# AdaLN block on one core: the first norm of a batch made tile by tile during the batch ahead of it

**Profiler page.** How to read it: one execution, slowest core, us unless ns; L and a number is a source line. 1 busy time by engine, 2 the same in 40 slices (tenths; PEclk the granted TensorE clock), 3 DMA queues, 4 the chain that set the end, 5 groups by cost and what they waited for, 6 DMA issues and landing times.

```text
span 2906.0 us, 41541 instructions
## 1 busy us (share of the span) xinstructions
PE 2682.2 (92%) x12889; PEld 2164.7 (74%) x12889; DVE 1818.2 (63%) x4070; ACT 1336.4 (46%) x2729; POOL 838.3 (29%) x364
## 2 busy tenths in 40 slices
PE   5799999998799999998799999998799999998999
PEld 3477877776587788776677778776588877786777
DVE  3466666667866666666866666667866666667443
ACT  3244444455444444445444444444444444446331
POOL 2133323330333333331333333231233333332212
PEclk8799999999899999999899999999999999999999
DMA  7522222222322222222322222222222222214211
GB/s 284 198 73 72 65 68 69 66 71 70 119 72 72 72 66 70 66 68 80 105 72 72 72 72 65 66 71 87 94 73 72 72 72 72 72 58 175 87 66 58
DMA packets 140549, 245.32 MB, mean 84 GB/s; under 512 B 7440, under 2 KB 74320, under 8 KB 139216
## 3 DMA queue, kind: packets, MB, share of 16 engines
q1 hardware_dynamic: 133520, 219.49, 22.9%
q10 hardware_dynamic: 6976, 25.20, 2.3%
HBM read 227.86 MB, written 16.81 MB: 84 GB/s over the span
## 4 chain that ended last, share of the span: by engine, by line
issue 56%; PE 18%; POOL 17%; DVE 7%; ACT 2%; POOLq 0%; DVEq 0%; DMA 0%; ACTq 0%; SPq 0%
POOL w_q_lo L441 8%; POOL w_o_lo L441 6%; PE bank L461 6%; PE bank L462 6%; PE bank L463 5%; DVE rotated L753 2%; POOL w_k_lo L441 2%; DVE swapped L750 1%; POOL w_v_lo L441 1%; PE bank L510 1%; DVE prob L782 1%; ACT swapped L622 1%; DVE prob L792 1%; PE bank L1249 0%; ACT swapped L621 0%
## 5 line engine op out<-in xcount | busy, mean ns | idle before, releaser
L441 POOL TENSOR_TENSOR w_o_lo<-stage,w_o_hi 128x1024 fp32r<-128x1024 f32 x128 | 308.0, 2406 | 581.7 <-ACT w_o_hi L436 581.7
L461 PE MATMUL bank<-hT_hi,w_q_hi 128*128 128x512 f32 x1024 | 404.2, 395 | 21.1 <-POOL w_q_lo L441 20.6
L462 PE MATMUL bank<-hT_lo,w_q_hi 128*128 128x512 f32 x1024 | 401.6, 392 | 0.0
L463 PE MATMUL bank<-hT_hi,w_q_lo 128*128 128x512 f32 x1024 | 401.3, 392 | 0.0
L461 PE MATMUL bank<-w_o_hi,qo_hi 128*128 128x512 f32 x1024 | 400.5, 391 | 0.0
L463 PE MATMUL bank<-w_o_hi,qo_lo 128*128 128x512 f32 x1024 | 399.4, 390 | 0.0
L462 PE MATMUL bank<-w_o_lo,qo_hi 128*128 128x512 f32 x1024 | 399.4, 390 | 0.0
L441 POOL TENSOR_TENSOR w_v_lo<-stage,w_v_hi 128x1024 fp32r<-128x1024 f32 x32 | 76.6, 2394 | 1033.7 <-ACT w_v_hi L436 1033.7
L441 POOL TENSOR_TENSOR w_q_lo<-stage,w_q_hi 128x1024 fp32r<-128x1024 f32 x128 | 312.7, 2453 | 193.1 <-ACT w_q_hi L436 193.1
L769 DVE TENSOR_TENSOR acc<-bank,acc 128x512 f32<-128x512 f32 x256 | 173.5, 688 | 298.2 <-PE bank L463 298.2
L638 ACT ACTIVATE prob<-prob,nbias 128x384 f32<-128x384 f32 (+2 forms) x512 | 273.6, 534 | 156.1 <-DVE nbias L782 149.0
(11 more groups left out here) (179 smaller groups left out, 5526.7 us busy)
## 6 DMA issues: line engine op xcount, KB each, us to landing
stage<-in_wq SPq DMA_DIRECT2D x128, 512.0 KB, 3.6
stage<-in_wo SPq DMA_DIRECT2D x128, 512.0 KB, 3.3
stage<-in_wk SPq DMA_DIRECT2D x33, 512.0 KB, 3.7
xb<-in_x ACTq DMA_DIRECT2D x32, 512.0 KB, 5.1
stage<-in_wv SPq DMA_DIRECT2D x32, 512.0 KB, 3.6
acc<-in_wmod SPq DMA_DIRECT2D x32, 512.0 KB, 5.5
wm<-in_wmod SPq DMA_DIRECT2D x8, 1024.0 KB, 12.3
x1s<-x_scratch SPq DMA_DIRECT2D x4, 2048.0 KB, 9.1
```

The lines of the kernel that those rows point to most:

```text
L441: eng.tensor_tensor(dst[1], src, dst[0].bitcast(F32), ALU.subtract).then_inc(s_split, 1)
L461: eng.matmul(o, st[0], mv_[0], start=start, stop=False)
L462: eng.matmul(o, st[0], mv_[1], start=False, stop=False)
L463: return eng.matmul(o, st[1], mv_[0], start=False, stop=stop)
```

**Starting point.**

- time, median of 3 runs: 2911.28 us (2909.23 to 2913.59)
- the profiled execution's own time: 2907.79 us
- its span: 2906.0 us, 41541 instructions
- granted TensorE clock, mean: 0.976
- TensorE busy: 2682.2 us (92%)
- VectorE busy: 1818.2 us (63%)
- ScalarE busy: 1336.4 us (46%)
- GpSimd busy: 838.3 us (29%)
- DMA moved: 245.32 MB, 84 GB/s over the span

**Computes.**

```python
mod = (silu(c) @ wmod).reshape(4, 6, 1, -1)
sa, ca, ga, sb, cb, gb = mod[:, 0], ..., mod[:, 5]        # ga, gb also pushed away from 0
h = layernorm(x) * (1 + ca) + sa
x = x + ga * attention(h, wq, wk, wv, wo)   # 32 query heads, 8 key/value heads, window 256, rope
h = layernorm(x) * (1 + cb) + sb
x = x + gb * ffn(h)                         # gate, best 2 of 8 low-rank experts
```

**Modification.** For batches 1 to 3 the first norm no longer stands between two batches. During groups 1 to 4 of the batch ahead, one tile of 128 rows at a time is loaded into lx, normed by VectorE, transposed by TensorE (8 transposes between halves 5 and 6 of an output projection), scaled by ScalarE, split by ScalarE and GpSimd, and both parts are stored to a scratch tensor. During the attention of the batch's last group they are read back into hT (8 transfers of 512 KB), and the first K projection of the next batch is spread over that attention. The residual stands between the output projections' additions of the last group. The clearing of acc goes from VectorE to GpSimd. The statistics of the second norm are no longer taken between batches: those of the first batch are taken during groups 1 to 4 of the last batch, those of the others in phase two, each during the batch ahead. The core of the diff:

```diff
+    hT_d = [nc.dram_tensor(f"hT_{z}_scratch", (BATCH * P, KT, SEQ), F32, kind="Internal").ap() for z in ("hi", "lo")]
...
+        with ExitStack() as a:
+            lx = sb(a, "lx", [P, D])
+            lf = sb(a, "lf", [P, KT, P])
+            l_hi, l_lo = split_pair(a, "l", [P, KT, P])
...
+        def sp_groups(eng, b, rows, store):
+
+            for t in range(QT):
+                n, i = b * KV + 1 + t, b * QT + t
+                for j in range(NC):
+                    if j == 2:
+                        eng.wait_ge(s_pv, QT * n)
+                        eng.dma_start(lx[:], rows(t)).then_inc(s_lx, 16)
+                    if j == 8 and store:
+                        eng.wait_ge(s_llo, i + 2)
+                        for z, tile in enumerate((l_hi, l_lo)):
+                            eng.dma_start(hT_d[z][bass.ds((b + 1) * P, P), :, t * P:(t + 1) * P], tile[:].bitcast(F32)).then_inc(s_hst, 16)
+                    sp_chunk(eng, n, j)
...
         def p1_sp(eng):
...
                 for j in range(NC):
-                    eng.wait_ge(s_split, 10 * n + j + 1)
-                    load_chunk(eng, (1 + j) % 2, j, (n + 1) % KV if j == 5 else n % KV)
+                    if j == 2:
+                        eng.wait_ge(s_proj, 6 * n + 1)
+                        eng.wait_ge(s_hst, 32 * QT * (b + 1))
+                        for q in range(KT // 2):
+                            for z in range(2):
+                                eng.dma_start(hT[z][:, 2 * q:2 * q + 2, :].bitcast(F32), hT_d[z][bass.ds((b + 1) * P, P), 2 * q:2 * q + 2, :]).then_inc(s_hl[q], 16)
+                    sp_chunk(eng, n, j)
...
+        def pe_tile(eng, n, i):
+
+            eng.wait_ge(s_lxn, i + 1)
+            eng.wait_ge(s_ptl, UNITS * (n + 1))
+            for k in range(KT):
+                m = eng.transpose(bank[5 + k // 4][:, (k % 4) * P:(k % 4 + 1) * P], lx[:, k * P:(k + 1) * P], ident_t[:])
+            m.then_inc(s_lt, 1)
...
+        K_LAST = (4, 5, 7, 8, 10, 11, 13, 14)
...
+                    if b1 is not None and k % 2 == 0:
+                        eng.wait_ge(s_hl[k // 2], 32 * b1)
...
         def p1_pe(eng):
             last = BATCH - 1
             with eng.Fori(0, last) as b:
-                pe_groups(eng, b)
+                pe_groups(eng, b, True)
                 n = b * KV + (KV - 1)
-                for half in range(6):
+                pe_attention(eng, n, K_LAST, b + 1)
+                for half in range(8):
                     pe_wo(eng, n, half)
-                for k in range(KT):
-                    pe_ln_chunk(eng, b + 1, k, 5 + k % 2)
-                for half in range(6, 8):
-                    pe_wo(eng, n, half)
-                pe_first_k(eng, n + 1, b + 1)
                 pe_qv(eng, n + 1)
...
+        def act_tile(eng, i):
+
+            eng.wait_ge(s_lt, i + 1)
+            for k in range(KT):
+                ins = eng.activation(lf[:, k, :], bank[5 + k // 4][:, (k % 4) * P:(k % 4 + 1) * P], ACT.Identity,
+                                     bias=modcur[:, 0, 0, k:k + 1], scale=modcur[:, 0, 1, k:k + 1])
+            ins.then_inc(s_laf, 1)
+            eng.wait_ge(s_laf, i + 2)
+            eng.activation(l_hi[:], lf[:], ACT.Copy).then_inc(s_lhi, 1)
...
         def p1_dve(eng):
...
-                dve_ln_mod(eng, b + 1)
-                dve_ln_stats(eng, b + 1, 2 * b + 2, lambda t: dve_wo(eng, n, t))
-                dve_ln_normalise(eng, b + 1)
-                dve_wo(eng, n, 4)
-                dve_wo(eng, n, 5)
-                for k in range(KT):
-                    dve_ln_chunk(eng, b + 1, k)
-                dve_wo(eng, n, 6)
-                dve_wo(eng, n, 7)
-                for t in range(QT):
-                    if t == QT // 2:
-                        dve_rope(eng, n + 1, 0)
-                    dve_residual(eng, b, t, 2 * b + 3)
-                dve_rope(eng, n + 1, 1)
...
+                dve_wo(eng, n, 0)
+                dve_rope(eng, n + 1, 0)
+                for half in range(1, 8):
+                    dve_wo(eng, n, half)
+                    if half in (3, 5):
+                        dve_residual(eng, b, half // 2 - 1, b + 2)
+                for t in (2, 3):
+                    dve_residual(eng, b, t, b + 2)
+                for r in range(1, 1 + GQ):
+                    dve_rope(eng, n + 1, r)
...
         def p2_dve(eng):
...
                 dve_us(eng, t, 0)
                 if t == 0:
                     res(3)
+                t1 = t + 1
+                if t1 < BATCH:
+                    eng.wait_ge(u_x[t1 % 2], 16 * (t1 // 2 + 1))
+                    for i in range(QT):
+                        dve_stats2(eng, i, x1s[t1 % 2][:, i, :], mv2[:, t1, i, :], STATS2 + 3 * QT * t + 3 * i)
+                    dve_chain2(eng, t1, lambda: None)
                 dve_us(eng, t, 1)
-                if t == BATCH - 2:
-                    eng.wait_ge(u_x[1], 32)
-                    for i in range(QT):
-                        dve_stats2(eng, i, x1s[1][:, i, :], mv2[:, BATCH - 1, i, :], STATS2 * (BATCH - 1) + 3 * i)
-                    dve_chain2(eng, 1, lambda: None)
```

More of the change, by code:

```diff
@@ L96, in adaln_block @@
         mvb = sb(top, "mvb", [P, QT, 2])
-        STATS2 = 3 * QT + 1
+        STATS2 = 4 * QT + 1
         s_id = sem("s_id")
@@ L231, in p0_dve @@
             eng.wait_ge(s_mod1, 8)
-            eng.wait_ge(s_mm1, SLICES)
             for u in range(EARLY + 1):
                 dve_mask(eng, 0, u)
-            eng.memset(acc[:], 0.0).then_inc(s_acc0, 1)
             for u in range(EARLY):
@@ L374, in adaln_block @@
         s_wor = sem("s_wor"); s_st2 = sem("s_st2")
+        s_lx = sem("s_lx"); s_lst = sem("s_lst"); s_lsq = sem("s_lsq"); s_lxn = sem("s_lxn"); s_lt = sem("s_lt")
+        s_laf = sem("s_laf"); s_lhi = sem("s_lhi"); s_llo = sem("s_llo"); s_hst = sem("s_hst"); s_hl = [sem(f"s_hl{i}") for i in range(KT // 2)]
+        TILE_STEPS = 3 + 8
         def bank_free(eng, n, name):
@@ L399, in load_chunk, with sp_chunk @@
             eng.dma_start(dst, src).then_inc(s_stage[slot], 16)
+        def sp_chunk(eng, n, j):
+            eng.wait_ge(s_split, 10 * n + j + 1)
+            load_chunk(eng, (1 + j) % 2, j, (n + 1) % KV if j == 5 else n % KV)
+        def sp_groups(eng, b, rows, store):
[10 more added lines that the diff above has]
+                    sp_chunk(eng, n, j)
+            with eng.Fori(1 + QT, KV) as g:
+                for j in range(NC):
+                    sp_chunk(eng, b * KV + g, j)
         def p1_sp(eng):
-            with eng.Fori(1, GROUPS) as n:
+            last = BATCH - 1
+            with eng.Fori(0, last) as b:
+                sp_groups(eng, b, lambda t: x_rows[bass.ds((b + 1) * SEQ + t * P, P), :], True)
+                n = (b + 1) * KV
                 for j in range(NC):
-                    eng.wait_ge(s_split, 10 * n + j + 1)
-                    load_chunk(eng, (1 + j) % 2, j, (n + 1) % KV if j == 5 else n % KV)
+                    if j == 2:
[5 more added lines that the diff above has]
+                    sp_chunk(eng, n, j)
+            eng.wait_ge(s_x1, 16 * QT + 16)
+            sp_groups(eng, last, lambda t: x1_d[t * P:(t + 1) * P, :], False)
         s_hi = sem("s_hi")
@@ L451, in first_chunk, with pool_tile, pool_groups, pool_first @@
                 eng.activation(dst[0], src, ACT.Copy).then_inc(s_hi, 1)
+        def pool_tile(eng, i):
+            eng.wait_ge(s_lhi, i + 1)
+            eng.tensor_tensor(l_lo[:], lf[:], l_hi[:].bitcast(F32), ALU.subtract).then_inc(s_llo, 1)
+        def pool_groups(eng, b, ln):
+            with eng.Fori(1, 1 + QT) as g:
+                for j in range(NC):
+                    pool_chunk(eng, b * KV + g, j)
+                    if ln and j == 5:
+                        pool_tile(eng, b * QT + g - 1)
+            with eng.Fori(1 + QT, KV) as g:
+                for j in range(NC):
+                    pool_chunk(eng, b * KV + g, j)
+        def pool_first(eng, b):
+            for j in range(NC):
+                pool_chunk(eng, b * KV, j)
+            if isinstance(b, int) and b == 0:
+                eng.wait_ge(s_mm1, SLICES)
+            else:
+                eng.wait_ge(s_fin, 2 * QT * b)
+            plain(eng.memset(acc[:], 0.0)).then_inc(s_acc0, 1)
         def p1_pool(eng):
+            last = BATCH - 1
             first_chunk(eng, True)
-            with eng.Fori(0, GROUPS) as n:
-                for j in range(NC):
-                    pool_chunk(eng, n, j)
+            pool_first(eng, 0)
+            pool_groups(eng, 0, True)
+            with eng.Fori(1, last) as b:
+                pool_first(eng, b)
+                pool_groups(eng, b, True)
+            pool_first(eng, last)
+            pool_groups(eng, last, False)
         def mm3(eng, o, st, mv_, start, stop):
@@ L524, in adaln_block, with pe_attention @@
         K_AT = (0, 1, 2, 3, 5, 7, 12, 13)
-        def pe_attention(eng, n, next_k):
+        K_LAST = (4, 5, 7, 8, 10, 11, 13, 14)
```

(169 more changed lines are left out.)

**Estimate beforehand.** TensorE was taken to bound the kernel within a batch, and a chain set by VectorE and ScalarE between batches. Terms -125 + 9 + 15 + 3 = -98 us gave 2813 us, 2790 to 2845 in 8 of 10 cases.

**After the run.** Run time went down by 2.5%.

The changed kernel takes 2839.28 us (median of 4 runs, 2832.82 to 2843.56); the kernel before took 2911.63 us in the same comparison (4 runs, 2909.23 to 2913.59). The ratio is 0.975, 95% interval 0.9729 to 0.9771: faster by 72 us. The profiled executions have spans of 2835.9 and 2906.0 us, 70.1 us apart.

What follows compares the result with a forecast made beforehand.

Steps and rivals of the forecast that it cites:

- A passage costs 41.66 us over a plain group: Between two batches: 193.70 us less two plain groups of 76.02 us; the change makes a passage nearly a plain group, -125 us.
- Eight transposes in each of 12 groups: In groups norming a tile: four transposes take 0.60 us, so 14 us at most, about 9 us if they overlap neighbours.
- An allowance of 5 us for each passage: At each passage: 4 MB of hT return within one attention and the residual pushes the ropes later; 15 us in all.
- Phase two loses 3 us: Statistics and chain run three times ahead of the second expert scaling: some 6 us lost in first batch, 3 regained in third.
- The strongest way to the other side: Tiles delay weight stream or projections 8 us per group, reload shows 20 us per passage: near 2945 us; slower given 0.03.

Runs made afterwards that it cites:

- the clearing moved: The changed kernel with GpSimd's clearing of acc moved from behind the tenth weight chunk of a passage to behind its eighth: 2838.29 us, passage 90.26 us.

**Why the prediction was right in its direction, and 26 us short.**

The main cause of the outcome is the passage between two batches, measured from VectorE's eviction of V in the last group ahead of the change of batch to the same eviction in the next group. TensorE sets the pace within a batch, where a plain group (no tile of the next norm in it) takes 76.03 us; a passage took 117.55 us on average before and takes 89.90 us now. Three times 27.7 us are 83.0 us gained. Most of it is the first norm, made tile by tile in the batch ahead: with the statistics and clearing put back on VectorE and the residual put behind the output projection, so that the moved norm (and the K projection that it allows) is all that is left in the passage, a passage took 97.80 us and the kernel 2860.24 us. That is 19.8 of 27.7 us. Statistics and clearing put back alone cost 4.6 us, the residual put back alone 2.9 us.

Term by term, the forecast was 2813 us (2790 to 2845) from -125, +9, +15 and +3 us; measured were 2839.28 us.

- *A passage costs 41.66 us over a plain group, three cost 125 us.* Right: all three together cost 124.6 us. It was priced from the distance of like instructions, not from busy time, and so holds the low clock too.
- *Eight transposes in each of 12 groups bring back about 9 us, 14 at most, and nothing else of a tile makes TensorE wait.* Nearly right: 11.5 us, 0.96 us a group. Windows of the changed kernel, a group with a tile, a plain one (length, busy time of TensorE, of its weight loads, of VectorE, ScalarE and GpSimd, granted clock, DMA share, GB/s):

```profile
217.30:294.30 77.00, 74.67 (x366) 61.54 (x365) 53.29 (x127) 44.01 (x92) 26.34 (x11) 1.00 0.28 89
448.20:524.20 76.00, 73.64 (x357) 60.70 (x357) 48.77 (x115) 37.22 (x80) 23.98 (x10) 1.00 0.22 70
```

  VectorE has 4.5 us more to do and ScalarE 6.8 us, TensorE 1.03 us, and only the last shows in the group's length. The transposes wait for nothing: they follow the matmul ahead of them.
- *An allowance of 5 us for each passage, 15 us in all, not read from a row.* This is the term that failed. A passage costs 13.9 us over a plain group, 41.6 us in all, 26.6 us more than allowed, which is as much as the whole miss. The others nearly cancel, by luck: 2.5 us more for the tiles, 3 less in phase two, 1.5 more elsewhere. It named two causes, the 4 MB read back within one attention, and the residual that delays the ropes. The reload costs 4.0 us: cut to 32 of 512 columns (the kernel leaves out the rest), a passage took 85.87 us. It is a wait of 1.9 us in the first passage, and a stretch at the lower clock after it (0.57 over 4 us). The larger cost had not been seen: ScalarE issues the loads of x (1.96 us) and the stores of the residual (3.52 us) in the middle of the copies that the ropes need. With the same transfers issued by SyncE a passage took 84.37 us, 5.5 us less, and the kernel 2815.8 us. The Trainium skill, page "DMA: Bandwidth & Descriptors", section "Issuing engines are not separate DMA queues", says that another issuing engine saves no more than the sequencer's time to start a transfer, usually small beside the transfer. The trace agrees in kind: 273.21 MB are moved in both cases, and the 5.5 us saved are about the 1.96 and 3.52 us of issuing. Here this small part counted, since it stood on an engine that TensorE waits for.
- *Phase two loses 3 us: some 6 lost in the first batch, 3 regained in the third.* Both moves are there, and the sum is off by 3: from the last mark to the end it is 284.0 us before and 283.9 now. The waits of TensorE in that stretch, before and changed:

```profile
PE bank L1287 <- DVE usT_lo L1185: 3.8, 1, 3.8
PE bank L461 <- DVE h_lo L1134: 3.4, 4, 1.4
PE bank L461 <- DVE us L1179: 3.3, 1, 3.3
```

```profile
PE bank L527 <- DVE us L1298: 8.5, 2, 5.2
PE bank L527 <- DVE h_lo L1253: 3.4, 4, 1.4
```

  The chain ahead of the second expert scaling costs a wait of 5.2 us in the first batch, and the 3.8 us of the third are gone, where the chain now stands ahead of the second scaling and TensorE waits over 1 us for nothing. Between them these two waits would lose 1.4 us; the time shows none of it.
- *The strongest way to the other side, tiles that delay the weight stream by 8 us in each of 12 groups and a reload in full view.* It did not come: 0.96 us a group and 4.0 us a passage.

What stays open is the rest of the passage. The reload and the issuing account for 4.0 and 5.5 of 13.9 us, each measured with the other in place. The remaining 4.4 us were not isolated, and whether the two add up was not tried. The wait for the next batch's first probabilities stands in that rest: in the first passage it is 3.6 us in the changed kernel, 3.5 with the small reload and 2.7 with SyncE issuing.

**What to carry to other kernels.**

Price a serial stretch by the distance between like instructions, less a plain period; what is to stay in that stretch afterwards should be priced in the same way, from rows, since the term set by an allowance here missed by 26.6 us. Work moved into periods that TensorE bounds costs what it costs TensorE, here about 1 us a group for some 11 us of work on VectorE and ScalarE. Transfers issued by an engine that evicts for the critical path sit in that engine's order: count their issue time there, or issue them from a queue that waits anyway.

**What the runs showed of the hardware.**

Two normalisations on VectorE (TENSOR_SCALAR, started at 757.35 us) took 2.08 us beside GpSimd's clearing of acc, which ran from 755.75 to 759.27, and 0.48 us without it. The Trainium skill, page "SBUF — State Buffer", section "Who interferes with whom", has VectorE, in the modes in which it uses two ports, and GpSimd share a pair of ports that the first comer holds for a whole instruction, and names tensor_scalar among what can enter such a mode. The trace agrees: the two ended at 759.43, right behind the clearing. Yet the gain from parting them was nil, as the end of a passage was then set by another gap. An addition of two tiles within a rope (TENSOR_TENSOR) was not slowed by the clearing (0.69 us at 756.41), but took 2.78 us at 748.94 beside GpSimd's making of a weight remainder, from 748.74 to 751.16.

That gap is at the turn of the batch loop, with no semaphore shown that it waits for: VectorE stands for 1.75 us and ScalarE for 3.55 us before the first instruction of the next turn in the changed kernel, and for 3.34 and 3.42 us with the clearing moved. In ScalarE's gap the DMA queues 8 and 14, which carry instructions, start three transfers (758 to 759 us, and 757 to 758 with the clearing moved); in the plain group from 600 to 676 us they start none. Over the span they carry 101 packets in the changed kernel and 53 in the one before. So loading of code at the turn is a candidate; no run isolated it.

Each of the two longer waits of TensorE in a passage was followed by a stretch at the lower clock, 0.57 and 0.50 over 4 us, and where the first wait was taken away, with most of the 4 MB read back, the clock stayed at 1.00. A passage was then 4.0 us shorter on average, about twice that wait of 1.9 us.
